# Macaron layer on eight cores: VectorE's outputs moved behind the next round's biases, and one value panel moved from GpSimd to VectorE

### What does this kernel compute?

```python
x = hidden_states                                   # (2, 512, 512) fp32
x = x + 0.5 * ffn(layernorm(x))                     # rms norm, silu(gate) * up, down; inner size 1792
x = x + attn(layernorm(x))                          # w_qkv, w_o
x = x + 0.5 * ffn(layernorm(x))

# attn: 32 query heads in 8 groups of 4, 8 key/value heads, head size 128
scores = einsum('bqhgd,bkhd->bhgqk', q, k) * 128 ** -0.5
attn = softmax(scores - slope * sqrt(distance), causal)
out = einsum('bhgqk,bkhd->bqhgd', attn, v) @ w_o
```

### What was edited?

Rounds 0 and 1 no longer end on VectorE with their output. `o_high(0)` and `o_low(0)` are done in round 1, `o_low(1)` in round 2, each behind the four biases of that round and ahead of its third `pt_low`. The third value panel's low part (`("v", 2)`) goes to VectorE, which does it in round 2 behind `scale_probs(3)`.

```diff
 LOW_ON_DVE = ({("gu", c) for c in range(1, 5)} | {("gu", 2 * p + 1) for p in WINO} | {("d", n) for n in range(NPAIR)} |
               {("q", g, n) for g in range(3) for n in range(2)} | {("v", 0), ("k", 0)} |
-              {("o", g, 1) for g in range(2, NG - 2)} |
+              {("v", MIXED_GROUPS // 2)} | {("o", g, 1) for g in range(2, NG - 2)} |
               {("gu2", s, 1) for s in range(3, NPAIR)} | {("d2", s) for s in range(2, NPAIR)})
...
                 if i == NG - 2:
                     scale_probs(NG - 1, QT - 2, QT - 1, 2)
+                if i == 1:
+                    o_high(0)
+                if 0 < i <= MIXED_GROUPS - 2:
+                    o_low(i - 1)
                 pt_low(i, 2)
                 if i < NG - 2:
                     scale_probs(i + 1)
                 elif i == NG - 2:
                     scale_probs(NG - 1, 0, QT - 2, 3)
+                if i == 2:
+                    low(("v", MIXED_GROUPS // 2))
                 if i + 2 < MIXED_GROUPS:
                     k_low(i + 2)
                     q_low(i + 2)
...
                 for panels in round_panels(i):
                     for panel in panels:
-                        if panel != ("d2", 2):
+                        if panel not in (("d2", 2), ("v", MIXED_GROUPS // 2)):
                             low(panel)
-                if i == 0:
-                    o_high(0)
-                if i + 2 < MIXED_GROUPS:
-                    o_low(i)
```

### What did one profiled run look like?

How to read it: one execution, slowest core, us unless ns; L and a number is a source line. 1 busy time by engine, 2 the same in 40 slices (tenths; PEclk the granted TensorE clock), 3 DMA queues, 4 the chain that set the end, 5 groups by cost and what they waited for, 6 DMA issues and landing times.

```text
span 292.3 us, 4667 instructions; the slowest of 8 cores (291.0 to 292.3 us)
## 1 busy us (share of the span) xinstructions
PE 286.0 (98%) x1710; PEld 252.7 (86%) x1710; DVE 206.3 (71%) x387; ACT 188.6 (65%) x376; POOL 125.5 (43%) x74
## 2 busy tenths in 40 slices
PE   7899999999999999999999999999999999999996
PEld 7798889998989898878998888978989898878885
DVE  3789999497887998886897626384546548367663
ACT  2466747464654876278777878667866758685741
POOL 3500044042333300750033998957956474479400
PEclk9999999999999999999999999999999999999999
DMA  6972443314141444334042667583747456258811
GB/s 147 299 260 109 151 140 113 118 54 128 44 140 70 144 135 155 84 131 147 0 136 85 209 179 212 189 234 129 221 140 215 145 149 212 74 152 234 279 53 38
DMA packets 12407, 42.78 MB, mean 146 GB/s; under 512 B 1376, under 2 KB 1632, under 8 KB 12384
## 3 DMA queue, kind: packets, MB, share of 16 engines
q1 hardware_dynamic: 12384, 42.47, 47.1%
HBM read 42.21 MB, written 0.26 MB: 145 GB/s over the span
## 4 chain that ended last, share of the span: by engine, by line
PE 92%; DVE 3%; DMA 2%; ACT 1%; issue 1%; SPq 0%
PE bank L1472 16%; PE bank L1474 16%; PE bank L1473 16%; PE bank L1574 6%; PE bank L1575 6%; PE bank L1576 6%; PE bank L1804 3%; PE bank L1809 3%; PE bank L1805 3%; PE bank L1762 2%; DMA raw<-w_gu_dram 2%; PE bank L1529 2%; PE bank L1668 1%; PE bank L1784 1%; PE bank L1792 1%; PE bank L1700 1%
## 5 line engine op out<-in xcount | busy, mean ns | idle before, releaser
L525 POOL TENSOR_TENSOR c_lo<-raw,c_hi 128x1024 fp32r<-128x1024 f32 x4 | 11.5, 2882 | 48.5 <-ACT c_hi L630 48.5
L525 POOL TENSOR_TENSOR wq_lo<-raw,wq_hi 128x1024 fp32r<-128x1024 f32 x10 | 24.2, 2434 | 14.4 <-ACT wq_hi L630 14.4
L1472 PE MATMUL bank<-d_hi,h_hi 128*128 128x512 f32 (+1 forms) x72 | 28.4, 394 | 0.0
L1473 PE MATMUL bank<-d_lo,h_hi 128*128 128x512 f32 (+1 forms) x72 | 27.7, 385 | 0.0
L1474 PE MATMUL bank<-d_hi,h_lo 128*128 128x512 f32 (+1 forms) x72 | 27.6, 384 | 0.0
L808 ACT ACTIVATE scores<-scores,neg_max 128x512 f32<-128x512 f32 (+3 forms) x32 | 17.8, 559 | 7.1 <-DVE neg_max L1251 7.1
L1270 DVE TENSOR_TENSOR pt_lo<-bank,pt_hi 128x512 fp32r<-128x512 f32 (+2 forms) x24 | 13.2, 553 | 11.2 <-ACT pt_hi L817 11.1
L525 POOL TENSOR_TENSOR gu_lo<-raw,gu_hi 128x1024 fp32r<-128x1024 f32 x6 | 16.8, 2817 | 7.5 <-ACT gu_hi L630 7.5
L525 POOL TENSOR_TENSOR wo_lo<-raw,wo_hi 128x1024 fp32r<-128x1024 f32 x8 | 19.2, 2408 | 0.5 <-ACT wo_hi L630 0.5
L1276 DVE TENSOR_TENSOR o_lo<-bank,o_hi 128x512 fp32r<-128x512 f32 x8 | 5.5, 692 | 18.2 <-ACT o_hi L822 18.1
L1251 DVE CUSTOM_DVE_ANT_0 scores<-bank,dist 128x512 f32<-128x512 f32 (+3 forms) x32 | 14.3, 485 | 3.7 <-PE bank L1474 3.7
(11 more groups left out here) (302 smaller groups left out, 1049.0 us busy)
## 6 DMA issues: line engine op xcount, KB each, us to landing
raw<-w_gu_dram SPq DMA_DIRECT2D x23, 512.0 KB, 4.4
raw<-w_q_dram SPq DMA_DIRECT2D x16, 512.0 KB, 4.4
raw<-w_o_dram SPq DMA_DIRECT2D x16, 512.0 KB, 4.4
raw<-w_d_dram SPq DMA_DIRECT2D x14, 512.0 KB, 4.4
raw<-w_v_dram SPq DMA_DIRECT2D x4, 512.0 KB, 3.6
raw<-w_k_dram SPq DMA_DIRECT2D x4, 512.0 KB, 4.4
x_others<-x_dram SPq DMA_DIRECT2D x3, 256.0 KB, 7.4
raw<-w_gu_dram SPq DMA_DIRECT2D x2, 256.0 KB, 5.6
```

The costliest lines, as they stand in the source:

```text
L525: pool.tensor_tensor(lo, raw[w % RING][:, :], f(hi), ALU.subtract).then_inc(low_pool_done, 1)
L1472: pe.matmul(dst, w_hi, m_hi, start=first, stop=False)
L1473: pe.matmul(dst, w_hi, m_lo, start=False, stop=False)
```

### What were the times without the change?

| | |
|---|---|
| time, median of 3 runs | 294.01 us (293.99 to 294.81) |
| profiled execution, its own time | 294.13 us |
| its span, slowest core | 292.3 us (cores 291.0 to 292.3) |
| TensorE matmul busy | 286.0 us, 98% |
| VectorE busy | 206.3 us, 71% |
| ScalarE busy | 188.6 us, 65% |
| GpSimd busy | 125.5 us, 43% |
| granted TensorE clock | full, in all 40 slices |
| GpSimd, low part of the third value panel | 2.54 us, starts at 182.01 |
| GpSimd, next: two query panels, one output panel | 184.51 (4.77 us), 189.25 (2.39 us) |
| ScalarE, high parts of these | value 180.86 (1.07), query 181.81 (2.01 for two), output 185.86 (2.02 for two) |
| VectorE, low part of a panel (line 1015) | median 1.22 us, 1.44 us for wo_lo |
| VectorE, o_high and o_low | 0.69 us each |

### What was predicted before the run?

The prediction took TensorE, 98% busy over the span, to bound the kernel where the change acts. Its terms, 0.28 + 0.36 + 0.75 = 1.39 us, gave 294.01 - 1.39 = 292.6 us, range 292.1 to 293.7.

### Faster or slower?

Run time went down by 0.59%.

The changed kernel takes 292.50 us, median of 6 runs, against 294.05 us for the kernel before: ratio 0.9941, 95% interval 0.9927 to 0.9955. The forecast was 292.6 us.

The account below looks back on a forecast made before the run.

Parts of the forecast that it names:

- All three stalls: TensorE's 256-column score waiting for its round's first bias in rounds 1, 2 and 3: 0.28, 0.36 and 0.79 us.
- TensorE-bound, so a lost wait comes back in full: TensorE, 98% busy, alone holds the chain of waits from 200 us; time lost inside attention rounds should return in full.
- Outputs ahead of the biases cost 0.28 us in round 1 and 0.36 us in round 2: VectorE finishes outputs before the first bias, delaying the 256-column score; moving them should remove 0.28 and 0.36 us.
- VectorE has idle time for the outputs behind the biases: Moved outputs fit idle VectorE stretches of 1.26 us before the last pt_low, long before project_out reads them.
- VectorE's subtraction of 3.30 us in round 3 was held up by GpSimd's: VectorE's wo_lo ahead of round 3's bias, usually 1.22 us, was held until GpSimd's wo_lo ended at 191.64.
- Most of the third stall goes by the value panel's move, 0.75 us: GpSimd, relieved of 2.54 us, runs about 1 us earlier; round 3's bias starts 0.75 us sooner, recovering most of 0.79.
- The slow way, that VectorE's new subtraction waits for GpSimd's query panels: It waits behind two 2.4 us panels; round 3 starts about 2 us late, 295.4 us; chance of any slower time 0.05.

### Why was the prediction right, and which terms were wrong?

The forecast of 292.6 us was a gain of 1.39 us, and 1.55 us were measured. All three stalls that it named went, the last one but for 0.16 to 0.21 us. Rounds 1 to 2, 2 to 3 and 3 to 4 became 0.42, 0.46 and 0.76 us shorter, where it had 0.28, 0.36 and 0.75 us. But it credited the value panel's move with what moving the outputs does by itself: by its sum the outputs alone would have gained 0.28 + 0.36 = 0.64 us, and they gained 1.48 us (293.82 to 292.34 us). That the total came out near owes to both parts being in the change.

**The main cause.** The kernel is faster because TensorE no longer waits in rounds 1, 2 and 3 for VectorE's first biases: the additions that empty a bank of one score before TensorE writes the next score into it. From round 1's transposes to round 4's the eight cores needed 47.78 us before and 46.14 us after, 1.64 us less; the whole kernel went from 294.05 to 292.50 us. Moving the outputs of rounds 0 and 1 behind the biases is enough for all of it: with that part alone, and the third value panel left with GpSimd, the stretch took 45.92 us and the kernel had a ratio of 0.9938 (0.9916 to 0.9960), while the whole change had 0.9941 (0.9927 to 0.9955).

**TensorE-bound, so a lost wait comes back in full: right.** Rounds 4 to 5 took 16.24 us before and 16.25 us after, TensorE was busy for 286.0 and 285.9 us, and the whole kernel became 1.55 us faster where rounds 1 to 4 had saved 1.64 us; the interval of the ratio is 0.4 us to either side.

**Outputs ahead of the biases cost 0.28 us in round 1 and 0.36 us in round 2: right in kind, too small.** These were read from the 256-column score alone. The program lets the 128-column score behind it wait for the second bias (that of 384 columns) in the same way. In round 1 it started 0.13 us after VectorE had gone on from that bias before the change (162.76 against 162.63), and 0.35 us after the change (161.44 against 161.09), so there the bias no longer held it. This second wait cost 0.14 us more; no run took it away by itself. Read up to the first query product, where no bias matters, the distance from the transposes was 1.69 us in round 1 and 1.77 us in round 2 before, and is 1.26 us in both after: 0.43 and 0.51 us. Of two waits in a row, only the first had been counted.

**VectorE has idle time for the outputs behind the biases: right.** After the change o_high began in round 1 at 164.34 us and o_low at 165.06. The low part of the probabilities behind them began at 165.69, 5.37 us after the round's transposes against 5.34 us before, and no wait of TensorE came of it.

**VectorE's subtraction of 3.30 us in round 3 was held up by GpSimd's: right, and shown.** In the changed kernel it still took 2.52 to 2.57 us. With GpSimd's wo_lo (the low part of its half of the output panel) cut to two columns and nothing else altered, VectorE's took 1.22 us and the rest of the stall, 0.16 to 0.21 us, went. GpSimd's wo_lo started first before the change, after it, and with the value panel alone moved; VectorE's then ended 1.07 to 1.09 us after GpSimd's, whatever the overlap. With the outputs alone moved VectorE started 0.10 to 0.32 us ahead and took 1.25 to 1.46 us; GpSimd's took 3.4 us in place of 2.4 and ended 2.26 to 2.27 us after VectorE's. The Trainium skill, SBUF — State Buffer, section Who interferes with whom, says that VectorE with two inputs in SBUF and a GpSimd operation that reads SBUF exclude each other, and that the one that issued first keeps the shared ports for its whole instruction. By that rule the order of the two starts decides who pays, and the trace agrees: of the two wo_lo subtractions the one that started later took 0.8 to 2.1 us longer than alone.

**What it takes to be first** is in the traces too. With the outputs alone moved, VectorE's wo_lo began 0.17 to 0.38 us before the end of GpSimd's query panels and ended 1.08 to 1.09 us after it, on all twelve cores read: it waited for the panel in work and then had its turn before GpSimd's next one. Before the change it began 0.15 to 0.30 us after that end, and GpSimd's wo_lo was already in work.

**Most of the third stall goes by the value panel's move, 0.75 us: right in size, but as the cause of a gain of its own this step failed.** With the panel off GpSimd, its wo_lo began 12.83 us after round 2's transposes in place of 14.06 us, where the prediction had about 1 us sooner, and rounds 3 to 4 went from 17.21 to 16.45 us. Alone, that move does remove the stall (rounds 1 to 4 in 46.86 us, 0.92 us less, kernel ratio 0.9967). But the outputs' move alone removes it too, with GpSimd's load as before. The prediction added up the three stalls one by one, and so left GpSimd's start in round 3 ahead of VectorE's by the 0.18 us of the trace before, as if the time saved in rounds 1 and 2 shifted both alike. It does not. GpSimd's panels hang on ScalarE's casts, and ScalarE worked through the stall of round 2: on the slowest cores its wv_hi cast began 5.69 us after round 2's transposes before (180.86 - 175.17) and with the outputs alone (180.02 - 174.33). VectorE's wo_lo hangs, through k_hi and k_lo, on TensorE's key projection, which lies behind the stall: ScalarE's first copy out of it, k_first, began 12.85 us after the transposes before (188.02 - 175.17) and 12.35 us with the outputs alone (186.68 - 174.33). So VectorE gained 0.5 us in this race. It had been behind by 0.18 to 0.36 us, and came first by 0.10 to 0.32 us on all cores read; among cores on which GpSimd's value panel took the same time (2.40 or 2.54 us, in both kernels) the difference is 0.5 us. The bias was then ready with its score, and the stall was gone. This account is read from the traces; no run held one of the two starts fixed.

**The two parts do not add.** Between round 1's transposes and round 4's, moving the outputs alone saves 1.86 us and moving the value panel alone 0.92 us; both together save 1.64 us. Both count round 3's stall. Together they even lose 0.22 us against the outputs alone: with its load lightened GpSimd starts its wo_lo 0.93 to 0.98 us ahead of VectorE, keeps the first place on all eight cores, and VectorE's subtraction of 2.5 us is just too long. In whole-kernel times this last difference is not resolved: the intervals of the two ratios overlap.

**The slow way, that VectorE's new subtraction waits for GpSimd's query panels: did not happen.** It took 1.22 us on every core read. It started 0.75 us ahead of GpSimd's two query panels, and it was these that paid: they took 5.08 us in place of 4.77 us. Timelines of VectorE and GpSimd after the change, slowest core:

```profile
180.79 1.22 DVE L1015 TENSOR_TENSOR wv_lo<-raw,wv_hi 128x1024 fp32r<-128x1024 f32 x1
...
181.54 5.08 POOL L525 TENSOR_TENSOR wq_lo<-raw,wq_hi 128x1024 fp32r<-128x1024 f32 x2 [2.35 <-ACT wq_hi L630]
```

### What carries over to other kernels?

An engine that is 98% busy can hide several stalls in distances between starts: compare the same stretch in several rounds, up to the first instruction that no suspect can hold up, and not only to the first one that waits. Where one engine's operation holds up another's, see which starts first and by how much, and what each start hangs on: a change that removes a stall moves only the work behind the stall, and a lead of 0.2 us can turn over by itself. Try each part of a change alone, as two parts may both be paid for the same stall.

### What did the runs show of the hardware that was not expected?

- The loser of the race can be either engine, and the loss is not small against the operation: a subtraction of 128x1024 took VectorE 1.22 us alone and up to 3.30 us behind GpSimd; GpSimd's took 2.4 us alone and 3.4 us behind VectorE's. The time spent held up is recorded as part of the operation, not as idle time before it.
- Also `scale_probs`, four in-place scalings with one SBUF input, seems affected: in round 3 after the change it took 1.3 us on six cores and 3.5 us on two; in round 1 it took 3.5 us on all eight after the change and on two of the eight before it. Rows of VectorE and GpSimd in round 1 after the change (timelines, slowest core):

```profile
166.23 3.50 DVE L1263 TENSOR_SCALAR scores<-scores,row_inv 128x512 f32<-128x512 f32 x4
...
167.24 4.77 POOL L525 TENSOR_TENSOR wq_lo<-raw,wq_hi 128x1024 fp32r<-128x1024 f32 x2 [0.79 <-ACT wq_hi L630]
```

It ended at 169.73 us, about when the first of GpSimd's two panels did (167.24 + 2.4 = 169.64). It cost nothing here: k_lo, begun at 169.65 us behind it, was in time, as rounds 1 to 2 took the same 13.40 to 13.43 us on all cores. That GpSimd's query panel is what stretched it is read from the overlap alone and was not tested.
